# Graph layer on one core: the places of the edges computed in two parts, and fewer edge groups in the node loop

## The chip, the cores and the metric

The kernel runs on one core of one Trainium2 chip. Its time is device microseconds (us) of one execution. The comparison is between the kernel before and the changed kernel, both run whole.

## The reference

One graph layer with 6250 nodes of 256 values and 106250 edges, then a linear attention over the nodes, then a layer of 8 experts. Cut to what matters here:

```python
xn  = layernorm(x)                                   # 6250 x 256
msg = relu(concat(xn[src], xn[dst], edge_attr) @ W1.T + b1) @ W2.T + b2   # 106250 edges
agg = segment_sum(msg, src, 6250)                    # per source node
gnn = gru(agg @ W_ih.T + b_ih, xn @ W_hh.T + b_hh, xn)
q, k, v = split(xn @ Wqkv)                           # 8 heads of 32
mix = layernorm_gamma(((softmax(k, nodes).T @ v) applied to softmax(q, 32)) @ Wout)
x   = x + gnn + mix
x   = x + expert_of_each_row(layernorm(x))           # top-1 of 8 experts
```

## The kernel before

The program is a row of stages, each a block in which the five engines run their own lists and meet at its end: `prepare`, `nodes`, `edges`, `gru`, `routing`, `experts`, `combine`. The change touches `prepare` and `nodes`.

**prepare.** The edges are to be sorted by source tile (49 tiles, or buckets, of 128 nodes), so that the stage `edges` can add each tile's messages with matrix products. All 106240 edges but 10 stand as 128 partitions by 830 columns; column 831 holds the last 10. VectorE (DVE in the profile) counts each bucket (`count`, 49 passes over 831 columns), works out where each bucket starts, and then finds for each edge its slot in the sorted order: `place` runs once for each bucket `b`. Its scan (line 399) ranks the edges of the bucket, starting from `carry[:, b]`; `mask` (line 394) marks the edges of the next bucket; a predicated copy (line 405) puts the ranks into `pos` where the mask stands. Three instructions over 831 columns, 49 times. Pool (GpSimd) is idle meanwhile.

**nodes.** Here Pool scatters the edge rows to their slots in device memory (`sorted_d`). 83 groups of 10 columns (`STEP`) are to be scattered, each in four steps, with two buffers `ea[:, h]`:

- SyncE (SP) loads the edge attributes of a group (`load_edges`, line 483), after the scatters that last used the buffer have landed.
- DVE makes the rows (`make_rows`, lines 490 to 495): a cast, three small copies, a subtraction.
- Pool issues ten indirect DMAs (`scatter`, line 502).
- SP may then load the buffer again.

Beside this the other engines do the work of the nodes. In order: DVE computes mean and variance of all tiles (line 785); then the **node loop** handles 50 node tiles, two in a turn (j = 0 and 1): DVE normalizes both (line 805), TensorE (PE) transposes them and multiplies by the weights (lines 632, 642, 653), ScalarE (ACT) copies out q, v and k, DVE does the rest (lines 814 to 841), SP stores. In each of the two tiles, DVE's list has one `make_rows` ahead of the tile's own work, and SP's has one `load_edges` ahead of the tile's stores. So the node loop carries 50 groups. Then comes the **context loop** (25 turns, `load_v` on SP, line 567, and line 677 on PE), which carries 2 groups for every 3 turns while `MID` lasts, and the **output loop** (25 turns, lines 875 to 895), which carries 17 groups. Both sizes follow from constants: before, 2 groups ahead of the node loop, 50 in it, 14 in the context loop, 17 in the output loop.

All engines run their lists in order. What DVE waits for, everything behind it on DVE waits for too; the same holds of SP's list.

Of the kernel before, what the change touches and what calls it, by code (L numbers as in the profile page):

```python
# [25 lines left out]
ds = bass.ds  # L26

P = 128
# [18 lines left out]
MID = NS // 2 - 1 - NT // 2 - LATE  # L47
NGT = -(-((E + NB * (P - 1)) // P) // (2 * RING)) * 2 * RING
# [12 lines left out]
assert NS * STEP == EC and NB <= 64 and NGT <= 1024  # L61
assert NS % 2 == 1 and 0 < LATE * SPREAD < NT // 2 and 0 < MID * SPREAD <= NT // 2


# [74 lines left out]
def apart(s, eng):  # L139

    eng.sem_inc(s.carried, 1)  # L141
# [20 lines left out]


def prepare(nc, s, a):

    with ExitStack() as ctx:
        def sb(name, shape, dt=F32):
            return ctx.enter_context(nc.sbuf_tensor(name, shape, dt))
# [12 lines left out]
        tmp_i = sb("tmp_i", [P, EC + 1], I32)  # L181
        bkt = sb("bkt", [P, EC + 1], BF16)
        eqm = sb("eqm", [P, 2, EC + 1], BF16)
        ranks = sb("ranks", [P, 2, EC + 1])
        onesb = sb("onesb", [P, EC + 1], BF16)
        cnt = sb("cnt", [P, NB])
# [5 lines left out]
        incl = sb("incl", [P, NB])  # L192
        carry = sb("carry", [P, NB])
        inclT = sb("inclT", [NB, 1])
# [24 lines left out]
        with nc.Block() as block:  # L219
# [120 lines left out]
            def _(v):  # L340
# [51 lines left out]

                def mask(b, k):
                    ch.mark(v.tensor_scalar(eqm[:, k, :], bkt[:, :], s.iota_f[:, ds(b, 1)], None, ALU.is_equal))

                def place(b, k):

                    ch.all_but(1)
                    ch.mark(v.tensor_tensor_scan(ranks[:, k, :], onesb[:, :], eqm[:, k, :], carry[:, ds(b, 1)],
                                                 ALU.mult, ALU.add))  # L400
                    ch.all_but(1)
                    mask(b + 1, 1 - k)
                    ch.all_but(1)
                    apart(s, v)
                    ch.mark(v.copy_predicated(s.pos[:, :], eqm[:, k, :].bitcast(U16), ranks[:, k, :]))

                ch.mark(v.memset(s.pos[:, :], 0.0))
                mask(0, 0)
                ch.all_but(0)
                base = ch.n  # L410
                with v.Fori(0, NB // UNROLL) as i:
                    for k in range(UNROLL):
                        ch.n = base + (i * UNROLL + k) * 3
                        place(i * UNROLL + k, k % 2)
                ch.n = base + NB // UNROLL * UNROLL * 3
                for b in range(NB // UNROLL * UNROLL, NB):
                    place(b, b % 2)
                ch.all_but(0)
# [3 lines left out]
def nodes(nc, s, a):  # L422

    with ExitStack() as ctx:
# [80 lines left out]
        with nc.Block() as block:  # L505
# [25 lines left out]
            def _(sp):  # L531
# [10 lines left out]
                sp.dma_start(rem[0:EREM, 0:ED], a.edge_attr[EC * P:E, :]).then_inc(rem_in, 16)  # L542
                with sp.Fori(0, NT // 2) as i:
                    for j in range(2):
                        t = 2 * i + j
                        load_edges(sp, j, i + 1)
# [10 lines left out]
                        sp.dma_start(s.gh_d[one].rearrange("t p f -> p (t f)"), gh[:, j, :]).then_inc(gh_st[j], 16)  # L557
                for j in range(2):
                    sp.wait_ge(qv_st[j], 16 * NT + 32)
                    sp.wait_ge(gh_st[j], 8 * NT + 16)  # L560
# [8 lines left out]

                with sp.Fori(0, MID) as k:  # L570
                    for m in range(SPREAD):
                        if m < 2:
                            load_edges(sp, m, k + 1 + NT // 2)
                        load_v(SPREAD * k + m)
# [23 lines left out]
                def load_turn(k, first):  # L598
                    for m in range(SPREAD):
                        if m < 2:  # L600
                            load_edges(sp, m, k + 1 + NT // 2 + MID)
                        load_q(SPREAD * k + m + 1)
                        load_x(SPREAD * k + m, first and m == 0)
# [164 lines left out]
            def _(v):  # L768
                ch = Chain(v, s.v_step, s.v_steps)
                for h in range(2):  # L770
                    make_rows(v, h, 0)
                v.tensor_copy(rem[0:EREM, AT_DST:AT_ROW].bitcast(I32), s.dst_i[0:EREM, EC:EC + 1])
# [25 lines left out]
                base = ch.n  # L798
                with v.Fori(0, NT // 2) as i:
                    for j in range(2):  # L800
# [6 lines left out]
                    for j in range(2):  # L807
                        t = 2 * i + j
                        make_rows(v, j, i + 1)
                        ch.n = base + t * 8  # L810
# [30 lines left out]
                        v.tensor_tensor(qs[:, j, :].rearrange("p (h e) -> p h e", e=DH), qe_v,  # L841
                                        qred[:, 1, :].unsqueeze(2).to_broadcast([P, HEADS, DH]), ALU.mult).then_inc(qs_ok, 1)
                ch.n = base + NT * 8

# [8 lines left out]
                with v.Fori(0, MID) as i:  # L853
                    for h in range(2):
                        make_rows(v, h, i + 1 + NT // 2)

# [42 lines left out]

                with v.Fori(0, LATE) as k:  # L900
                    for m in range(SPREAD):
                        if m < 2:
                            make_rows(v, m, k + 1 + NT // 2 + MID)
                        output(SPREAD * k + m)
# [996 lines left out]
def build(nc, a):  # L1901
    with ExitStack() as ctx:
# [46 lines left out]
        with ExitStack() as graph:  # L1949
# [7 lines left out]
            with ExitStack() as early:  # L1957
# [8 lines left out]
                s.bhhb = eb("bhhb", [P, H3])  # L1966
                s.gammab = eb("gammab", [P, H])
                s.dst_i = eb("dst_i", [P, EC + 1], I32)
                s.pos = eb("pos", [P, EC + 1])
# [43 lines left out]
```

## Time and profile before

| | us |
|---|---|
| median of 3 runs | 3459.89 (3458.32 to 3463.04) |
| the profiled execution's own time | 3456.71 |
| its span, first to last instruction | 3455.0 |
| PE busy | 2427.9 (70% of the span) |
| DVE busy | 2006.0 (58%) |
| Pool busy | 1886.8 (55%) |
| `prepare` ends, first load of `nodes` is issued | 229.2 |
| node loop begins and ends | 258.3 to 929.6 |
| first gather of the stage `edges` | 1369.5 |

Of the span, the first 229 us belong to DVE almost alone. From there to about 1357 us Pool's scatters run. After that the profile is that of `edges` (PE 100% busy) and of the later stages, in which nothing is changed. The rows below are read so: start in us from the span's start, duration in us, engine, line, operation, result<-inputs, shape, and in brackets how long the engine was idle before it and what ended that.

### The profile page before, as it was taken

Reading aid. Unit: us, or ns where it says so; the run is one execution under the profiler, and the core shown is the slowest. Engines: PE = TensorE matmul, PEld = TensorE weight load, DVE = VectorE, ACT = ScalarE, POOL = GpSimd, SP = SyncE. Lnnn points to the kernel's source line nnn. Section 1 sums busy time; section 2 is a strip of 40 time slices with the busy share of each in tenths; the row PEclk is TensorE's granted clock in tenths of the full one; section 3 lists DMA queues with packets and bytes.
Section 4 is the critical chain, followed back from the end, with each engine's and each line's share of the span. In section 5 each row is a group of like instructions: output and inputs, shape, how many; then the busy total and the mean of one; then the engine's idle time right before and its main releaser. Section 6 shows DMA issues by size and latency. Waiting matters only on the chain. (4 is left out here: it accounts for less than half of the span.)

```text
span 3455.0 us, 56820 instructions
## 1 busy us (share of the span) xinstructions
PE 2427.9 (70%) x12745; PEld 1797.2 (52%) x12746; DVE 2006.0 (58%) x4659; ACT 1196.0 (35%) x2703; POOL 1886.8 (55%) x1922
## 2 busy tenths in 40 slices
PE   2006666666533542999999999999899871889880
PEld 1003333333333331888888888888644360777770
DVE  8994545545511444666667666666566653555654
ACT  1001111111122432444444444444366520555540
POOL 1027777777677676777777777777500005222215
PEclk7557787777756666999999999999999955999995
DMA  5214454454433554555555555555644412222205
GB/s 192 80 28 146 146 156 152 147 156 149 144 106 113 160 159 123 153 156 158 160 154 160 155 159 161 153 160 159 115 132 133 132 76 99 79 70 79 81 33 154
DMA packets 438516, 451.53 MB, mean 131 GB/s; under 512 B 153193, under 2 KB 375199, under 8 KB 437297
## 3 DMA queue, kind: packets, MB, share of 16 engines
q1 hardware_dynamic: 361335, 255.29, 25.1%
q0 software_dynamic: 77136, 195.69, 19.4%
q8 instruction: 21, 0.34, 0.0%
q14 instruction: 24, 0.20, 0.0%
HBM read 309.72 MB, written 152.03 MB: 134 GB/s over the span
## 5 line engine op out<-in xcount | busy, mean ns | idle before, releaser
L977 POOL DMA_INDIRECT qg<-q_tab,eb x880 | 845.4, 961 | 290.1 <-issue 227.2
L502 POOL DMA_INDIRECT sorted_d<-ea,slot_i x830 | 815.5, 983 | 309.3 <-issue 239.5
L1109 DVE TENSOR_TENSOR big_s<-big_s,bank 128x257 f32 x880 | 369.1, 419 | 271.7 <-PE bank L1016 257.4
L1061 ACT ACTIVATE r_full<-hq 128x512 f32<-128x512 f32 x440 | 277.8, 631 | 605.9 <-DVE hq L1102 605.9
L1016 PE MATMUL bank<-r_full,onehots 128*128 128x257 f32 x1760 | 458.7, 383 | 0.9 <-ACT r_full L1061 0.9
L1006 PE MATMUL bank<-big_p,ohT 128*128 x1760 | 347.7, 279 | 0.0
L1003 PE MATMUL bank<-w1c_high,eaT 128*128 128x256 f32 x880 | 322.4, 366 | 0.0
L1016 PEld LDWEIGHTS bank<-r_full,onehots 128*128 128x128 f32 x1760 | 303.1, 192 | 30.6 <-ACT r_full L1061 1.6
L1102 DVE TENSOR_TENSOR hq<-bank,qg 128x512 f32<-128x512 f32 x440 | 301.1, 684 | 13.1 <-DMA qg<-q_tab,eb 8.0
L993 PE MATMUL bank<-ident_r,onehots 128*128 128x128 f32 x880 | 249.0, 347 | 83.6 <-DVE onehots L1094 80.7
L490 DVE CAST ea<-ea 128x640 fp32r<-128x640 f32 x83 | 42.2, 508 | 453.8 <-DMA ea<-in_edge_attr 449.0
L632 PE MATMUL bank<-ident,xn 128*128 128x128 f32 x100 | 27.8, 433 | 372.4 <-DVE xn L805 372.4
L642 PE MATMUL bank<-fused_w,xnT 128*128 128x512 f32 x400 | 246.9, 775 | 34.8 <-ACT xnT L724 34.8
L1004 PE MATMUL bank<-w1c_low,eaT 128*128 128x256 f32 x880 | 246.9, 281 | 0.0
L1008 PE MATMUL bank<-p,ohT 128*128 x880 | 241.1, 274 | 0.0
L1094 DVE TENSOR_TENSOR onehots<-iota_f,eb 128x256 fp32r<-128x256 f32 x440 | 184.2, 419 | 83.0 <-DMA eb<-sorted_d 81.2
L632 PEld LDWEIGHTS bank<-ident,xn 128*128 128x128 f32 x100 | 17.1, 205 | 378.9 <-issue 378.2
L994 PE MATMUL bank<-ident,eb 128*128 128x128 f32 x880 | 201.9, 281 | 0.0
L993 PEld LDWEIGHTS bank<-ident_r,onehots 128*128 128x128 f32 x880 | 125.6, 143 | 130.7 <-ACT eaT L1056 55.8
L1806 POOL DMA_DIRECT2D y_d<-y x64 | 34.9, 549 | 277.9 <-DVE y L1777 277.7
L642 PEld LDWEIGHTS bank<-fused_w,xnT 128*128 128x128 f32 x400 | 96.2, 253 | 153.9 <-issue 109.1
L1003 PEld LDWEIGHTS bank<-w1c_high,eaT 128*128 128x128 f32 x880 | 170.2, 193 | 5.3
(292 smaller groups left out, 5243.6 us busy)
## 6 DMA issues: line engine op xcount, KB each, us to landing
eb<-sorted_d SPq DMA_DIRECT2D x110, 520.0 KB
ea<-in_edge_attr SPq DMA_DIRECT2D x83, 320.0 KB
gh_d<-gh SPq DMA_DIRECT2D x50, 384.0 KB
ght<-gh_d SPq DMA_DIRECT2D x50, 384.0 KB, 3.1
incoming<-in_L_ffn_w SPq DMA_DIRECT2D x16, 1024.0 KB, 5.1
qg<-q_tab,eb POOLq DMA_INDIRECT x880
sorted_d<-ea,slot_i POOLq DMA_INDIRECT x830
xt<-x_pad SPq DMA_DIRECT2D x102, 128.0 KB
```

Source lines behind the costliest of these rows:

```text
L502: g.indirect_dma_start(out=s.sorted_d, out_offset=OFF(ap=slot_i[:, h, j:j + 1], axis=0), in_=ea[:, h, j, :], in_offset=None).then_inc(scat ...
L642: last = nc.tensor.matmul(s.bank[bank][:, 0:right.shape[2]], xnT[:, j, c, :], right[:, c, :], start=c == 0, stop=c == 1)
L977: g.indirect_dma_start(out=qg[:, q, j, :], out_offset=None, in_=s.q_tab, in_offset=OFF(ap=eb[:, c, n % LOAD, j, AT_DST:AT_ROW].bitcast(I32 ...
L993: nc.tensor.transpose(bank[:, (2 + j) * P:(3 + j) * P].bitcast(F32R), onehots[:, n, j, :], ident_r[:, :])
L1003: nc.tensor.matmul(into, eaT[:, q, j, :], w1c_high[:, :], start=True, stop=False)
L1004: nc.tensor.matmul(into, eaT[:, q, j, :], w1c_low[:, :], start=False, stop=False)
L1006: nc.tensor.matmul(into, ohT[:, q, j, :], s.big_p[:, ds(block_of[j] * 2 * H + part * H, H)], start=False, stop=False)
L1008: last = nc.tensor.matmul(into, ohT[:, q, j, :], s.p3[:, ds(block_of[j] * H, H)], start=False, stop=True)
L1016: last = nc.tensor.matmul(s.bank[S_BANKS[n % 2][j]][:, 0:SW], onehots[:, n, j, :].bitcast(F32), r_full[:, n % 4, j, :], start=True, stop=True)
L1061: nc.scalar.activation(r_full[:, n % 4, :, 0:H], hq[:, n % 4, :, :], ACT.Relu).then_inc(r_ok, 1)
L1102: v.tensor_tensor(hq[:, n % 4, :, :].rearrange("p j f -> p (j f)"), s.bank[2 + b][:, :], qg[:, q, :, :].rearrange("p j f -> p (j f)"), ALU ...
L1109: v.tensor_tensor(rows, rows, s.bank[S_BANKS[n % 2][j]][:, 0:SW], ALU.add).then_inc(s_ok, 1)
```

## The change

`place` and `mask` become functions that take a range of columns. In `prepare` they now handle only columns 0 to 159 (`HEAD`), which are the first 16 groups (`EARLY`). So that the rest can go on from there, each bucket's last rank is copied into `carry` (one more instruction). The other 671 columns are placed in `nodes`, in a new loop ahead of the statistics and the node loop: in each of 8 turns (`T_NODE`) DVE makes the rows of two groups and places six buckets, three behind each group; the last bucket follows. SP's loads for these groups stand in a short loop of their own. The tiles for placing now lie in `s.p3`, which `nodes` fills only later.

So 16 groups are scattered ahead of the node loop, not 2. The node loop carries 38: `NODE_STEPS` gives both tiles of a turn a group, then only the first tile of the next, and so on by turns. The context loop carries 12, the output loop 17 as before.

```diff
+EARLY = 16
+HEAD = EARLY * STEP
+FOUR = NT // 8
+NODE_STEPS = ((0, 1), (2,), (3, 4), (5,))
+T_NODE = EARLY // 2
+T_TAIL = T_NODE + 3 * FOUR
+T_MID = T_TAIL + 1
-MID = NS // 2 - 1 - NT // 2 - LATE
+MID = NS // 2 - T_MID - LATE
...
+def place(s, v, ch, b, k, lo, hi, more):
+
+    bkt, eqm, ranks, onesb, carry = placing_tiles(s)
+    ch.all_but(1)
+    ch.mark(v.tensor_tensor_scan(ranks[:, k, lo:hi], onesb[:, lo:hi], eqm[:, k, lo:hi], carry[:, ds(b, 1)],
+                                 ALU.mult, ALU.add))
+    ch.all_but(1)
+    mask(s, v, ch, b + 1, 1 - k, lo, hi)
+    ch.all_but(1)
+    apart(s, v)
+    ch.mark(v.copy_predicated(s.pos[:, lo:hi], eqm[:, k, lo:hi].bitcast(U16), ranks[:, k, lo:hi]))
+    if more:
+        ch.mark(v.tensor_copy(carry[:, ds(b, 1)], ranks[:, k, hi - 1:hi]))
...
-                        place(i * UNROLL + k, k % 2)
+                        place(s, v, ch, i * UNROLL + k, k % 2, 0, HEAD, True)
...
+                with sp.Fori(1, T_NODE) as i:
+                    for h in range(2):
+                        load_edges(sp, h, i)
...
-                for h in range(2):
-                    make_rows(v, h, 0)
+                mask(s, v, ch, 0, 0, HEAD, EC + 1)
+                ch.all_but(0)
+                base = ch.n
+                with v.Fori(0, T_NODE) as i:
+                    for m in range(6):
+                        if m % 3 == 0:
+                            make_rows(v, m // 3, i)
+                        ch.n = base + (6 * i + m) * 3
+                        place(s, v, ch, 6 * i + m, m % 2, HEAD, EC + 1, False)
+                ch.n = base + 6 * T_NODE * 3
+                place(s, v, ch, NB - 1, 0, HEAD, EC + 1, False)
+                ch.all_but(0)
...
-                        make_rows(v, j, i + 1)
+                        if j < len(steps):
+                            make_rows(v, steps[j] % 2, turn + steps[j] // 2)
...
+                with v.Fori(0, FOUR) as k:
+                    for u in range(4):
+                        two_tiles(4 * k + u, T_NODE + 3 * k, NODE_STEPS[u])
+                two_tiles(4 * FOUR, T_TAIL, (0, 1))
```

What this does to the order of instructions is shown at three places. First DVE in `prepare`, one bucket's place. Before (a scan is printed as SCALAR_TENSOR_TENSOR):

```order
L399 SCALAR_TENSOR_TENSOR ranks<-onesb,carry,eqm 128x831
L100 REGISTER_ALU
L394 ISA
L394 TENSOR_SCALAR eqm<-bkt,iota_f 128x831
L100 REGISTER_ALU
L405 COPY_PREDICATED pos<-eqm,ranks 128x831
```

and now, where `p3` is the tile in which masks, ranks and ones lie:

```order
L191 SCALAR_TENSOR_TENSOR p3<-p3,carry 128x160
L108 REGISTER_ALU
L184 ISA
L184 TENSOR_SCALAR p3<-p3,iota_f 128x160
L108 REGISTER_ALU
L197 COPY_PREDICATED pos<-p3 128x160
L199 COPY carry<-p3 128x1
```

The same three instructions run over 160 columns, and a copy of one column is added.

Second, DVE at the head of `nodes`, in the new loop; there were no such rows before, only two `make_rows` without anything between them:

```order
L510 CAST ea<-ea 128x10x64
L511 ISA
L511 COPY ea<-dst_i 128x10
L512 ISA
L512 COPY ea<-rowl 128x10
L513 REGISTER_ALU
L513 COPY slot_i<-pos 128x10
L514 REGISTER_ALU
L515 TENSOR_TENSOR ea<-ea 128x10x64
L108 ISA
L191 ISA
L191 SCALAR_TENSOR_TENSOR p3<-p3,carry 128x671
```

Behind each group's rows stand three buckets' scan, mask and predicated copy over 671 columns, while Pool scatters the group.

Third, DVE in the node loop, where the first tile of a turn ends and the second begins. Before, in every turn:

```order
L839 TENSOR_SCALAR qred<-qred 128x8
L91 REGISTER_ALU
L841 TENSOR_TENSOR qs<-qe,qred 128x256
L490 CAST ea<-ea 128x10x64
L491 ISA
L491 COPY ea<-dst_i 128x10
```

Now, in every second turn of the 24 (in the others a cast of `ea` stands here as before):

```order
L881 TENSOR_SCALAR qred<-qred 128x8
L99 REGISTER_ALU
L883 TENSOR_TENSOR qs<-qe,qred 128x256
L856 TENSOR_TENSOR pf<-bank,b1b 128x256
L99 ISA
L858 TENSOR_REDUCE qred<-bank 128x8
```

The second tile's own work follows at once on the first's, with no edge rows to wait for.

## Rows read from the trace of the kernel before

**Rows 1.** Engines by stretch: `prepare`'s placing, then the node loop (PEclk: granted clock)

```profile
73.50:228.70 155.20, 0.00 (x0) 0.00 (x0) 154.77 (x149) 0.00 (x0) 0.00 (x0) 0.50 0.18 65
258.20:929.60 671.40, 444.80 (x1304) 240.43 (x1304) 340.53 (x951) 119.56 (x275) 488.15 (x497) 0.77 0.50 151
```

**Rows 2.** DVE by line in the placing: busy us, mean ns, idle

```profile
L399 DVE TENSOR_TENSOR_SCAN ranks<-onesb,carry,eqm 128x831 f32<-128x831 bf16 x49 | 95.0, 1939 | 0.4 <-DVE eqm L394 0.4
L405 DVE COPY_PREDICATED pos<-eqm,ranks 128x831 f32<-128x831 uint16 x49 | 52.9, 1080 | 0.0
L394 DVE TENSOR_SCALAR eqm<-bkt,iota_f 128x831 bf16<-128x831 bf16 x50 | 20.7, 415 | 0.0
```

**Rows 3.** Timeline, DVE: a scan over 49 columns

```profile
65.63 0.26 DVE L370 TENSOR_TENSOR_SCAN incl<-ones,tiles 128x49 f32<-128x49 f32 x1
```

**Rows 4.** Timeline: head of `nodes`, first load, first scatter, statistics, first normalized tile

```profile
229.23 1.05 SPq L483 DMA_DIRECT2D ea<-in_edge_attr  x2
235.52 1.39 POOL L502 DMA_INDIRECT sorted_d<-ea,slot_i  x1 [3.63 <-DVE ea L495]
...
258.27 0.74 DVE L805 TENSOR_SCALAR xn<-xt,mean,rstd 128x256 f32<-128x256 f32 x2 [1.11 <-issue]
```

**Rows 5.** Timeline: a group's first two scatters, and the cast for the group after

```profile
958.82 0.95 POOL L502 DMA_INDIRECT sorted_d<-ea,slot_i  x1 [0.30 <-issue]
960.08 0.96 POOL L502 DMA_INDIRECT sorted_d<-ea,slot_i  x1 [0.30 <-issue]
...
963.75 0.49 DVE L490 CAST ea<-ea 128x640 fp32r<-128x640 f32 x1 [17.43 <-DMA ea<-in_edge_attr]
```

**Rows 6.** Timeline: three indirect DMAs of Pool, each under an instruction of DVE

```profile
640.91 0.82 DVE L495 TENSOR_TENSOR ea<-ea 128x640 fp32r<-128x640 f32 x1
641.24 1.32 POOL L502 DMA_INDIRECT sorted_d<-ea,slot_i  x1 [0.31 <-issue]
...
929.43 13.35 DVE L847 TENSOR_REDUCE kmax<-big_s 128x1 f32<-128x6250 f32 x2
929.92 0.96 POOL L502 DMA_INDIRECT sorted_d<-ea,slot_i  x1 [0.30 <-issue]
...
1367.47 10.77 DVE L1081 MEMSET big_s<- 128x12850 f32 x1 [25.04 <-issue]
1369.54 9.70 POOL L977 DMA_INDIRECT qg<-q_tab,eb  x1 [11.61 <-DMA eb<-sorted_d]
```

**Rows 7.** Timeline: one turn of the node loop

```profile
608.11 0.73 DVE L805 TENSOR_SCALAR xn<-xt,mean,rstd 128x256 f32<-128x256 f32 x2 [0.26 <-issue]
...
611.16 6.44 PE L642 MATMUL bank<-fused_w,xnT 128*128 128x512 f32 x8 [1.39 <-ACT xnT L724]
...
620.91 3.60 PE L642 MATMUL bank<-fused_w,xnT 128*128 128x512 f32 x8
621.70 0.43 DVE L841 TENSOR_TENSOR qs<-qe,qred 128x256 f32<-128x256 f32 x1
624.35 2.74 PE L642 MATMUL bank<-whhT,xnT 128*128 128x512 f32 x8
627.45 0.49 DVE L490 CAST ea<-ea 128x640 fp32r<-128x640 f32 x1 [5.32 <-DMA ea<-in_edge_attr]
628.82 0.41 DVE L814 TENSOR_TENSOR pf<-bank,b1b 128x256 f32<-128x256 f32 x1
634.94 0.74 DVE L805 TENSOR_SCALAR xn<-xt,mean,rstd 128x256 f32<-128x256 f32 x2 [0.26 <-issue]
```

**Rows 8.** Timeline: context loop, SP's loads with groups, then PE's turns without

```profile
1087.45 0.39 SPq L483 DMA_DIRECT2D ea<-in_edge_attr  x1
1100.20 0.38 SPq L483 DMA_DIRECT2D ea<-in_edge_attr  x1
...
1111.88 0.71 PE L677 MATMUL bank<-gh,vt 128*128 128x129 f32 x4 [0.74 <-DMA gh<-v_d]
1115.48 0.71 PE L677 MATMUL bank<-gh,vt 128*128 128x129 f32 x4 [0.82 <-DMA gh<-v_d]
```

More of the change, by code:

```diff
@@ L62 @@
 assert NS % 2 == 1 and 0 < LATE * SPREAD < NT // 2 and 0 < MID * SPREAD <= NT // 2
+assert EARLY % 2 == 0 and NT == 8 * FOUR + 2 and 3 * EARLY == NB - 1
 class Shared:
@@ L161, in batch_norm_factors, with placing_tiles, mask @@
     ch.then(v.tensor_tensor(var, var, tmp, ALU.add))
+def placing_tiles(s):
+    C = EC + 2
+    bkt, onesb = s.p3[:, 0:EC + 1], s.p3[:, C:C + EC + 1]
+    eqm = s.p3[:, 2 * C:4 * C].rearrange("p (k n) -> p k n", k=2)[:, :, 0:EC + 1]
+    ranks = s.p3[:, 4 * C:8 * C].bitcast(F32).rearrange("p (k n) -> p k n", k=2)[:, :, 0:EC + 1]
+    return bkt, eqm, ranks, onesb, s.carry
+def mask(s, v, ch, b, k, lo, hi):
+    bkt, eqm, ranks, onesb, carry = placing_tiles(s)
+    ch.mark(v.tensor_scalar(eqm[:, k, lo:hi], bkt[:, lo:hi], s.iota_f[:, ds(b, 1)], None, ALU.is_equal))
+def place(s, v, ch, b, k, lo, hi, more):
+    bkt, eqm, ranks, onesb, carry = placing_tiles(s)
+    ch.all_but(1)
[8 more added lines that the diff above has]
+        ch.mark(v.tensor_copy(carry[:, ds(b, 1)], ranks[:, k, hi - 1:hi]))
 def prepare(nc, s, a):
@@ L181, in prepare @@
         tmp_i = sb("tmp_i", [P, EC + 1], I32)
[L182 to L185, printed above, removed]
+        bkt, eqm, ranks, onesb, carry = placing_tiles(s)
         cnt = sb("cnt", [P, NB])
@@ L192, in prepare @@
         incl = sb("incl", [P, NB])
-        carry = sb("carry", [P, NB])
         inclT = sb("inclT", [NB, 1])
@@ L390, in _ @@
                     ch.mark(v.tensor_scalar(s.blk_i[0:1, lo:hi], s.bank[5 + k][0:1, 0:hi - lo], float(NB - 1), None, ALU.min))
[L393 to L405, printed above, removed]
                 ch.mark(v.memset(s.pos[:, :], 0.0))
-                mask(0, 0)
+                mask(s, v, ch, 0, 0, 0, HEAD)
                 ch.all_but(0)
@@ L412, in _ @@
                     for k in range(UNROLL):
-                        ch.n = base + (i * UNROLL + k) * 3
-                        place(i * UNROLL + k, k % 2)
-                ch.n = base + NB // UNROLL * UNROLL * 3
+                        ch.n = base + (i * UNROLL + k) * 4
+                        place(s, v, ch, i * UNROLL + k, k % 2, 0, HEAD, True)
+                ch.n = base + NB // UNROLL * UNROLL * 4
                 for b in range(NB // UNROLL * UNROLL, NB):
-                    place(b, b % 2)
+                    place(s, v, ch, b, b % 2, 0, HEAD, True)
                 ch.all_but(0)
@@ L542, in _, with two_tiles @@
                 sp.dma_start(rem[0:EREM, 0:ED], a.edge_attr[EC * P:E, :]).then_inc(rem_in, 16)
-                with sp.Fori(0, NT // 2) as i:
+                with sp.Fori(1, T_NODE) as i:
+                    for h in range(2):
+                        load_edges(sp, h, i)
+                def two_tiles(i, turn, steps):
                     for j in range(2):
                         t = 2 * i + j
-                        load_edges(sp, j, i + 1)
+                        if j < len(steps):
+                            load_edges(sp, steps[j] % 2, turn + steps[j] // 2)
                         one = ds(t, 1)
@@ L557, in _ @@
                         sp.dma_start(s.gh_d[one].rearrange("t p f -> p (t f)"), gh[:, j, :]).then_inc(gh_st[j], 16)
+                with sp.Fori(0, FOUR) as k:
+                    for u in range(4):
+                        two_tiles(4 * k + u, T_NODE + 3 * k, NODE_STEPS[u])
+                two_tiles(4 * FOUR, T_TAIL, (0, 1))
                 for j in range(2):
@@ L798, in _, with two_tiles @@
                 base = ch.n
-                with v.Fori(0, NT // 2) as i:
+                def two_tiles(i, turn, steps):
                     for j in range(2):
@@ L842, in _ @@
                                         qred[:, 1, :].unsqueeze(2).to_broadcast([P, HEADS, DH]), ALU.mult).then_inc(qs_ok, 1)
+                with v.Fori(0, FOUR) as k:
+                    for u in range(4):
+                        two_tiles(4 * k + u, T_NODE + 3 * k, NODE_STEPS[u])
+                two_tiles(4 * FOUR, T_TAIL, (0, 1))
                 ch.n = base + NT * 8
@@ L854, in _ @@
                     for h in range(2):
-                        make_rows(v, h, i + 1 + NT // 2)
+                        make_rows(v, h, i + T_MID)
                 v.wait_ge(ctx_mm, NT + 2)
@@ L1967, in build @@
                 s.gammab = eb("gammab", [P, H])
+                s.carry = eb("carry", [P, NB])
                 s.dst_i = eb("dst_i", [P, EC + 1], I32)
```

7 lines of the change are left out of this document (4 added, 3 removed).

## The prediction

> **What bounds the kernel now.** I read the engines' busy time by stretch first, then the timeline at the places that the change touches. In `prepare`'s placing DVE is busy 154.77 of 155.20 us and no other engine works [rows 1], so each us saved there is a us of the kernel. From then on Pool has 83 groups of ten scatters. A scatter's pitch is 1.26 us [rows 5], so a group takes 12.6 us at best.
>
> The node loop is the surprise. It lasts 671.4 us for 50 groups [rows 1], that is 13.4 us a group and 26.83 us a turn (608.11 to 634.94 in [rows 7]), so Pool isn't its bound, though it is close. The chain runs through SP's order. SP loads the second tile's edges only after it has stored the first tile, DVE finishes the first tile at 622.13 and then waits 5.32 us for that load (cast at 627.45). Only then comes the second tile's own work, 6.1 us from 628.82 to 634.94 [rows 7]. The context loop, in contrast, is bound by Pool: two loads of groups lie 12.75 us apart, and turns without a group take 3.6 us [rows 8]. The output loop carries the same 17 groups before and after, and I leave it as it is.
>
> **The change, part by part.**
>
> *Opening.* A bucket's place takes 3.15 us: 155.2 less 0.8 for a memset, by 49. Its three instructions last 1.94, 0.42 and 1.08 us [rows 2], 3.44 together, so each starts about 0.1 before the last one ends. For 160 columns I scale the scan between 831 columns (1.94) and 49 (0.26 [rows 3]): 0.50. The mask and the predicated copy, with a fixed part of 0.16 (the small scan's 0.26 less its 49 columns), come to 0.21 and 0.34 (estimates). The added copy of one column is about that fixed part, 0.15. That is 1.20 less overlaps, plus register instructions that no longer hide: I take 1.0 a bucket, with 0.8 and 1.3 as bounds. The opening gets shorter by 49 x (3.15 - 1.0) = **105.4 us** (90.7 to 115).
>
> *The new stage ahead of the node loop.* Before, from the first edge load to the first normalized tile it is 29.0 us (229.23 to 258.27 [rows 4]): 6.3 to the first scatter, then 22.7 for the statistics. Now 16 groups and 49 places of 671 columns stand between. A place there takes 3.15 x 671/831 = 2.55 us. Without any conflict Pool sets the pace: DVE needs 1.4 for the rows (627.45 to 628.82 [rows 7]) and 7.65 for three places, less than 12.6. The last group's rows begin 4.9 us into the scatter of the group before it (958.82 to 963.75 [rows 5]). So 14 x 12.63 + 4.9 + 1.4 + four places 10.2 = 193.3 us.
>
> But there is a conflict, and the trace shows its law. At 640.91 DVE subtracts, with two inputs in SBUF; Pool's DMA that begins at 641.24 takes 1.32 instead of 0.96 us, and DVE ends at 641.73. Under a DVE reduction of one input and 6.7 us, Pool's takes 0.96. Under DVE's memset of 10.77 us it takes 9.70: it ends 1.0 us after the memset does, at 1378.24 [rows 6]. So such an instruction of DVE holds a DMA of Pool back until it ends, however long it is. The Trainium skill says the same of the engines ("GPSIMD Engine Reference", Key points): Pool shares its SBUF interfaces with VectorE, with contention from instructions in a two-port mode or with two SBUF inputs; the trace agrees (0.36 us in the first pair). By that rule the new stage is the dear one below, without it the 193.3.
>
> The scan reads two SBUF tensors (`onesb`, `eqm`), as the subtraction does, and so does the predicated copy. No row has Pool at work under either, so I bound it: no hold gives 12.6 us a group. With the hold, a scatter that was released at a scan's end lasts about 0.83 more and the next starts 0.30 later, 1.13 in all; but the next scan starts 0.2 + 0.8 = 1.0 after that end, so it catches the next scatter too. Pool then gets one scatter per place, 2.55 us, for the three places behind each group, and seven at 1.26: 7.65 + 8.84 + 0.2 for the rows' own holds = 16.7 us a group. In the first group DVE places without a break and Pool needs about 20. 20 + 13 x 16.7 + 4.9 + 1.4 + 10.2 = 253.6. I take the hold, since the subtraction with its two inputs is the nearest row. The stage costs 6.3 + 253.6 + 22.7 - 29.0 = **+253.6 us** (193.3 without the hold).
>
> *Node loop.* In 12 of 25 turns the second tile has no rows and no load. Its own work starts as soon as DVE is free at 622.1 and PE has the first product, whose matmuls begin at 620.91 and last 3.60 for two products: 622.9 instead of 628.82. PE's last product for it ends at 627.1 (624.35 + 2.74), which gives back 0.3. So such a turn takes 26.83 - 5.9 + 0.3 = 21.2 us, and 12 x 5.65 = **-67.8**. Pool needs 75.6 us for the six groups of four turns, which take 96: it is no bound. SP still loads the first tile's edges at the same point of its list, and those arrive before PE's product.
>
> *TensorE's clock.* In a turn the first tile's two products take 6.44 us and the second's 3.60 [rows 7]: the clock is at 1.2 GHz after PE's idle time and at 2.4 later, 0.77 of full speed over the loop [rows 1]. After a turn without second rows, PE is idle for about 2 us and not 8. If it then keeps 2.4 GHz, the next turn's first product comes 1.7 earlier, and 1.65 of it reach DVE: up to 20 us in 12 turns. If not, nothing. I take **-10**.
>
> *Context loop.* One cycle of 25.5 us (two groups and three turns) becomes three turns of 3.6 without groups: **-15** (0 to -18, the 0 if Pool is behind for another reason).
>
> *Sum.* -105.4 + 253.6 - 67.8 - 10 - 15 = +55.4. On the profiled execution (3456.7) that is 3512.1. The median of the runs stands 3.2 above it, so 3515.
>
> **The rivals.**
>
> *No hold under the scans.* For it: no row has a scan and a Pool DMA together, and a scan takes 2.3 ns a column, so it may leave the port half free. Against it: the 8.7 us of waiting under the memset didn't depend on how busy the port was. Then the stage costs 60.3 less, the sum is -4.9 and the time 3455, and with the clock kept, 3445. It decides from a group time of about 13.0 us downward: only there is the kernel faster than before. This is the case of the other sign.
>
> *Two scatters per place.* If DVE's next scan is itself held back by Pool by 0.15 us or more, the second scatter slips in ahead of it. Six scatters fit into three places, a group takes about 13.6: +14 on the last case, 3469.
>
> *The node loop gives nothing,* because another wait of 5 us takes the place of the load (the store of `xn`, or `xt`'s next load, which SP issues earlier now and not later). 3515 + 78 = 3593. Little speaks for it.
>
> **How the numbers follow.** The hold 0.70, no hold 0.18, two per place 0.08, no gain in the node loop 0.04. The likeliest case's own range is 3492 to 3540: the opening's bounds (-10, +15), the clock (10 either way), the stage by 8. For 8 times in 10 the range reaches down to the case without a hold and leaves out its lower part: 3450 to 3540. A measurement of this kernel can tell some 0.2%, 7 us, from no change. Faster by more than that (below 3453): 0.10, from the no-hold case with a cheap opening or the clock kept. Within it: 0.10, the rest of that case and some of the third. Slower: 0.80.
>
> **What would show it.** The opening right: first edge load near 124 us. The hold right: Pool's DMAs in the new stage last far over 0.96 us, with starts about 2.55 apart while DVE places, and 16.7 a group; the first normalized tile near 407, not 346. The node loop right: turns alternate between 26.8 (or 25.2 with the clock up) and 21.2, and DVE's wait for `ea` before the second tile is gone in every second one. The context loop right: 15 us shorter. The prediction is wrong if scatters keep their 1.26 pitch under scans; then the sign hangs on a few us of the opening.

## The result, and the profile of the changed kernel

The changed kernel takes 3537.57 us (median of 4 runs, 3533.62 to 3541.88), the kernel before 3459.94 in the same comparison (4 runs, 3458.32 to 3463.04). The ratio is 1.0224, with a 95% interval of 1.0206 to 1.0241: slower by 2.2%, or 78 us. The profiled execution took 3539.48 us, its span is 3537.7.

The stages by stretch, after. The columns are as in [rows 1]; the stretches are the opening's placing, the new stage up to the first normalized tile, the node loop, the context loop, the output loop, `edges`, and the stages behind it:

```profile
74.40:131.50 57.10, 0.00 (x0) 0.00 (x0) 52.72 (x196) 0.05 (x1) 0.00 (x0) 0.50 0.49 172
131.50:407.20 275.70, 0.00 (x0) 0.00 (x0) 170.82 (x293) 1.48 (x2) 215.39 (x166) 0.50 0.21 60
407.20:1019.90 612.70, 443.40 (x1304) 238.92 (x1304) 325.52 (x891) 119.86 (x275) 367.81 (x374) 0.79 0.47 146
1019.90:1215.20 195.30, 77.59 (x321) 61.64 (x322) 34.79 (x80) 54.05 (x156) 124.37 (x129) 0.57 0.37 107
1215.20:1442.20 227.00, 105.83 (x287) 72.12 (x285) 101.19 (x329) 82.19 (x121) 165.35 (x170) 0.61 0.53 157
1442.20:2570.70 1128.50, 1069.33 (x7877) 912.72 (x7877) 761.08 (x1751) 510.22 (x1314) 846.10 (x880) 0.98 0.56 154
2570.70:3537.70 967.00, 715.07 (x2893) 498.76 (x2891) 525.68 (x1198) 420.11 (x815) 211.85 (x185) 0.84 0.30 96
```

The last four stretches of the kernel before, for comparison (its first ones are [rows 1]):

```profile
929.40:1138.80 209.40, 77.16 (x321) 62.07 (x322) 38.11 (x90) 54.12 (x156) 143.71 (x149) 0.57 0.38 109
1138.80:1367.50 228.70, 100.89 (x286) 70.50 (x285) 101.09 (x330) 82.19 (x121) 167.27 (x170) 0.64 0.53 156
1367.50:2492.50 1125.00, 1071.63 (x7876) 915.01 (x7877) 760.64 (x1751) 509.40 (x1314) 844.48 (x879) 0.98 0.56 154
2492.50:3455.00 962.50, 714.91 (x2893) 498.71 (x2892) 525.71 (x1198) 420.26 (x815) 210.50 (x185) 0.85 0.30 96
```

So the 82.7 us between the two spans stand in these places (profiled executions):

| | before | after | difference | predicted |
|---|---|---|---|---|
| start to first edge load | 229.23 | 131.56 | -97.7 | -105.4 |
| first edge load to first normalized tile | 29.0 | 275.6 | +246.6 | +253.6 |
| node loop | 671.2 | 612.7 | -58.5 | -77.8 |
| context loop | 209.4 | 195.3 | -14.1 | -15 |
| output loop | 228.7 | 227.0 | -1.7 | 0 |
| `edges` and behind it | 2087.5 | 2095.5 | +8.0 | 0 |

**Opening.** DVE by line, after; these rows answer to [rows 2]:

```profile
L191 DVE TENSOR_TENSOR_SCAN p<-p,carry 128x160 f32<-128x160 bf16 x49 | 27.0, 551 | 4.2 <-DVE p L184 0.3 <-DVE carry L199 0.2
L197 DVE COPY_PREDICATED pos<-p 128x160 f32<-128x160 uint16 x49 | 16.7, 340 | 0.0
L184 DVE TENSOR_SCALAR p<-p,iota_f 128x160 bf16<-128x160 bf16 x49 | 11.5, 235 | 0.0
L199 DVE COPY carry<-p 128x1 f32 x48 | 7.0, 147 | 0.0
```

The four take 0.55, 0.34, 0.24 and 0.15 us, 1.27 together. A bucket takes 57.1 / 49 = 1.165: DVE is idle for 4.2 us ahead of the 49 scans, about 0.09 each.

**New stage.** Timeline after, at the first group's scatters; these rows answer to [rows 4] and [rows 6]:

```profile
131.56 1.05 SPq L503 DMA_DIRECT2D ea<-in_edge_attr  x2
137.72 1.49 POOL L522 DMA_INDIRECT sorted_d<-ea,slot_i  x1 [3.50 <-DVE ea L515]
...
139.36 1.60 DVE L191 TENSOR_TENSOR_SCAN p<-p,carry 128x671 f32<-128x671 bf16 x1
139.51 2.22 POOL L522 DMA_INDIRECT sorted_d<-ea,slot_i  x1 [0.31 <-issue]
...
141.96 1.60 DVE L191 TENSOR_TENSOR_SCAN p<-p,carry 128x671 f32<-128x671 bf16 x1
142.04 2.29 POOL L522 DMA_INDIRECT sorted_d<-ea,slot_i  x1 [0.30 <-issue]
...
407.23 0.74 DVE L846 TENSOR_SCALAR xn<-xt,mean,rstd 128x256 f32<-128x256 f32 x2 [1.13 <-issue]
```

Pool's DMA that begins 0.15 us into the scan ends at 141.73, that is 0.77 after the scan does (140.96). The next ends at 144.33, 0.77 after the next scan (143.56). One scatter starts for each place, 2.53 us apart and not 1.26. The page has the mean of all 830 scatters, 1048 ns after, where the kernel before had 983:

```profile
L522 POOL DMA_INDIRECT sorted_d<-ea,slot_i x830 | 870.0, 1048 | 427.3 <-issue 233.7
```

The first scatter of the second group comes 19.9 us behind that of the first, and the fourteen groups after the first take 231.6 us in all, 16.5 each in the mean (single ones 15.6 to 17.7).

**Node loop.** Timeline of DVE after: the third and the fourth turn of a round of four. The rows answer to [rows 7]; `qs` is the last instruction of a tile, `xn` the first of the next turn:

```profile
480.02 0.73 DVE L846 TENSOR_SCALAR xn<-xt,mean,rstd 128x256 f32<-128x256 f32 x2
485.25 0.49 DVE L510 CAST ea<-ea 128x640 fp32r<-128x640 f32 x1 [4.49 <-DMA ea<-in_edge_attr]
...
492.65 0.42 DVE L883 TENSOR_TENSOR qs<-qe,qred 128x256 f32<-128x256 f32 x1
493.75 0.42 DVE L856 TENSOR_TENSOR pf<-bank,b1b 128x256 f32<-128x256 f32 x1 [0.68 <-PE bank L672]
...
499.57 0.42 DVE L883 TENSOR_TENSOR qs<-qe,qred 128x256 f32<-128x256 f32 x1
503.00 0.74 DVE L846 TENSOR_SCALAR xn<-xt,mean,rstd 128x256 f32<-128x256 f32 x2 [3.01 <-issue]
```

The second tile begins 0.68 us after the first ends, where before it waited 5.32 for the load. But behind it DVE stands for 3.01 us ahead of `xn`, and nothing that the profile shows ended that wait ("issue"). This is at 503.00, where the four turns' code jumps back to its start. Turns with two groups take 26.3 to 26.7 us in the mean, the second turn of four 21.2, and the fourth 23.9 (but 21.1 the last time, when nothing jumps back). The queue of instructions (q14) has one packet in the node loop before, and 30 after, about five in each round of four turns. The lines are before and after:

```profile
q14 instruction: 1, 0.01, 0.0%
...
q14 instruction: 30, 0.25, 0.1%
```

### The profile page after: what moved, and what is told of

It reads as the page before. It is cut to its first block and busy times, and to the rows that moved or that the text cites. A ratio compares the mean times of both kernels' runs of the same rounds, so it can differ in the third digit from the quotient of the medians.

```text
span 3537.7 us, 57188 instructions
## 1 busy us (share of the span) xinstructions
PE 2429.7 (69%) x12745; PEld 1794.6 (51%) x12746; DVE 2034.7 (58%) x4856; ACT 1196.9 (34%) x2703; POOL 1944.2 (55%) x1922
## 5 line engine op out<-in xcount | busy, mean ns | idle before, releaser
L522 POOL DMA_INDIRECT sorted_d<-ea,slot_i x830 | 870.0, 1048 | 427.3 <-issue 233.7
L1051 PE MATMUL bank<-w1c_low,eaT 128*128 128x256 f32 x880 | 246.6, 280 | 0.0
```

Of the source, the lines that this page charges most:

```text
L522: g.indirect_dma_start(out=s.sorted_d, out_offset=OFF(ap=slot_i[:, h, j:j + 1], axis=0), in_=ea[:, h, j, :], in_offset=None).then_inc(scat ...
L1051: nc.tensor.matmul(into, eaT[:, q, j, :], w1c_low[:, :], start=False, stop=False)
```

## The experiments

All medians are of 4 to 6 runs; the kernel before stood at 3459.2 us beside the first four (7 runs) and at 3459.4 beside the last four (11 runs).

### The places back in the opening stage

```diff
-                mask(s, v, ch, 0, 0, 0, HEAD)
+                mask(s, v, ch, 0, 0, 0, EC + 1)
...
-                        place(s, v, ch, i * UNROLL + k, k % 2, 0, HEAD, True)
+                        place(s, v, ch, i * UNROLL + k, k % 2, 0, EC + 1, False)
...
-                    for m in range(6):
-                        if m % 3 == 0:
-                            make_rows(v, m // 3, i)
-                        ch.n = base + (6 * i + m) * 3
-                        place(s, v, ch, 6 * i + m, m % 2, HEAD, EC + 1, False)
...
+                    for m in range(2):
+                        make_rows(v, m, i)
```

> All 49 places go back into the opening stage over all 831 columns; everything else is as in the changed kernel: 16 groups scattered ahead of the node loop, 38 in it, 12 in the context loop. This leaves Pool alone with its 16 groups, with no scan on DVE beside them. Theory of the hold: a group ahead of the node loop takes 12.6 us instead of 16.5, and the time from the first edge load to the first normalized tile falls from 275.6 to about 207 us (6.3 to the first scatter, 14 x 12.63, 4.9, 1.4 for the rows and 22.7 for the statistics, less what DVE does not place at the end); the opening gets back its 97.7 us. Time near 3537 + 98 - 69 = 3566 us. Rival, Pool's scatters are slow there because of the DMA engines or of the short loop of loads: the group stays near 16.5 us, and the time is near 3625 us. Node loop as in the changed kernel (612.6 us) by both.

Measured: 3549.05 us (3536.83 to 3553.51), ratio to before 1.0262 (1.0239 to 1.0284). The stage up to the first normalized tile, and the node loop:

```profile
228.70:442.30 213.60, 0.00 (x0) 0.00 (x0) 42.87 (x146) 1.53 (x2) 157.92 (x166) 0.50 0.27 77
442.30:1023.40 581.10, 418.78 (x1304) 229.02 (x1304) 323.57 (x890) 120.28 (x275) 369.97 (x374) 0.86 0.50 153
```

One scatter of it, with DVE idle:

```profile
264.98 0.96 POOL L522 DMA_INDIRECT sorted_d<-ea,slot_i  x1 [0.30 <-issue]
```

Without places beside them a group takes 12.8 us and the stage 213.6, 62 less than the changed kernel's 275.7. Of the 62, about 10 are DVE's own four places behind the last group's rows, and 52 are the slower groups ahead of them. So the places are what slows the scatters, and the rival (16.5 us a group, from the DMA engines or the loop of loads) is out. The median is 17 us below the 3566 of the expectation. What I had not reckoned with is the second row: the node loop, whose instructions are the same as in the changed kernel, takes 581.1 us and not 612.7. Its instruction queue has 5 packets there, not 30. The profiled execution (3536.83 us, clock 0.827 over the whole) is the fastest of the four runs; the other three took 3545.8 to 3553.5 at a clock of 0.813 to 0.817. So the parts sum to less than the median, and the 581.1 is a reading of the best run.

### The scan's ones in PSUM

The scan reads its ones from a bank of PSUM, filled once; it then has one input in SBUF. `TWO_ONES` is the value whose 4 bytes are two ones in bf16. The predicated copy keeps its two inputs in SBUF.

```diff
-    ch.mark(v.tensor_tensor_scan(ranks[:, k, lo:hi], onesb[:, lo:hi], eqm[:, k, lo:hi], carry[:, ds(b, 1)],
+    ch.mark(v.tensor_tensor_scan(ranks[:, k, lo:hi], (s.ones_ps if s.in_psum else onesb)[:, lo:hi], eqm[:, k, lo:hi], carry[:, ds(b, 1)],
...
+                s.in_psum = True
+                s.ones_ps = s.bank[2][:, :].bitcast(BF16)[:, 0:EC + 1]
+                ch.mark(v.memset(s.bank[2][:, 0:EC // 2 + 1], TWO_ONES))
```

> One edit: in the new stage the scan reads its ones from a bank of PSUM instead of SBUF, so that it has one SBUF input. Masks and the predicated copy stay as they are. Theory of the hold (a Pool DMA waits for the end of a DVE instruction with two SBUF inputs or in a two-port mode, and the scan is the one that does the harm): Pool's DMAs start 1.26 us apart under the scans, a group takes about 13.1 us instead of 16.5, the last group's rows come 45 to 50 us earlier: 3537 - 48 = 3489 us (3484 to 3496). Rival, the predicated copy and the mask do as much of it: a group stays above 15 us and the time above 3515. Rival, Pool is slowed by how much DVE moves and not by single instructions: about half of the gain, 3513.

Measured: 3480.53 us (3478.96 to 3488.84), ratio 1.0067 (1.0044 to 1.009); against the changed kernel -57.0 (3489 was expected). Timeline at the same place as above:

```profile
139.53 1.60 DVE L192 TENSOR_TENSOR_SCAN p<-bank,carry,p 128x671 f32<-128x671 bf16 x1
140.76 0.96 POOL L523 DMA_INDIRECT sorted_d<-ea,slot_i  x1 [0.30 <-issue]
141.34 0.90 DVE L198 COPY_PREDICATED pos<-p 128x671 f32<-128x671 uint16 x1
142.02 1.02 POOL L523 DMA_INDIRECT sorted_d<-ea,slot_i  x1 [0.30 <-issue]
...
147.62 1.96 POOL L523 DMA_INDIRECT sorted_d<-ea,slot_i  x1 [0.30 <-issue]
147.90 0.89 DVE L198 COPY_PREDICATED pos<-p 128x671 f32<-128x671 uint16 x1
```

The scan takes 1.60 us as before, but the scatter that starts beside it (140.76 within 139.53 to 141.13) takes 0.96. A scatter that starts under, or just ahead of, the predicated copy is still held: 147.62 + 1.96 is 0.79 behind the copy's end at 148.79, and 142.02 + 1.02 is 0.80 behind the end at 142.24. A group takes 12.9 us, the first one 14.6, and the first normalized tile comes at 357.7 and not 407.2, 49.5 earlier. This settles what did the harm: beyond one fill of the bank, neither the number of instructions nor their length has changed, only where one input of the scan lies. The rivals, that the predicated copy and the mask do as much of it (a group above 15 us), or that it goes by how much VectorE moves (half of the gain), are out. The Trainium skill ("GPSIMD Engine Reference", Key points) names two SBUF inputs of a VectorE instruction as what contends with Pool; by that rule the input in PSUM should free the scatter, and the trace agrees (0.96 in place of 2.22 us).

The rest of the 57.0 us came mostly in the node loop, which no edit touches here, with its 30 packets and the wait at the jump as in the changed kernel:

```profile
357.70:962.30 604.60, 434.53 (x1304) 235.82 (x1304) 324.44 (x891) 119.87 (x275) 367.84 (x374) 0.81 0.48 147
```

It takes 604.6 us where the changed kernel's takes 612.7. So some 8 us of difference between two profiles' node loops need no edit in them.

### The node loop written out

```diff
-                with sp.Fori(0, FOUR) as k:
+                for k in range(FOUR):
...
-                with v.Fori(0, FOUR) as k:
+                for k in range(FOUR):
```

> The node loop's six passes of four turns are written out for VectorE and SyncE, with no loop; the instructions and waits are the same. In the changed kernel the turn that ends a pass takes 24.1 us where the same turn in the middle of a pass takes 21.2, with DVE idle 3.0 us ahead of the next pass, and the instruction queue moves 30 packets in the loop where it moved 1 before. Theory: the jump back over a long body has to fetch its instructions again, 2.9 us at each of five jumps: written out it is 5 x 2.9 = 14.5 us shorter, 3523 us. Rival, the 3 us come from the wait for xt or xn's store in that turn: no change, 3537. Rival, code that is never repeated must be fetched all the way and stalls at more places: slower, 3545 or more.

Measured: 3498.76 us (3495.04 to 3504.66), ratio 1.0118 (1.0097 to 1.0139); against the changed kernel -38.8. The wait of 3.01 us is gone and the fourth turn takes 20.7 us in the mean. The node loop of this kernel, and what its instruction queue carries:

```profile
408.80:981.40 572.60, 418.97 (x1304) 229.29 (x1304) 325.77 (x890) 120.19 (x275) 369.10 (x374) 0.84 0.52 155
```

```profile
q14 instruction: 13, 0.11, 0.1%
```

The gain is more than the wait at the jump, and more than expected (3523): five times 3 us are 15, and the loop is 40 shorter. The granted clock is 0.84 and not 0.79, and PE is busy for 419.0 and not 443.4 us with the same 1304 groups of matmuls: more of its work was done at 2.4 GHz.

### Statistics behind each early group

`statistics` holds the one instruction for a tile's mean and variance (line 825 of the changed kernel).

```diff
+                        if m % 3 == 2:
+                            for q in range(3):
+                                statistics(v, ch, 6 * i + m // 3 * 3 + q)
...
+                for t in range(6 * T_NODE, NT):
+                    statistics(v, ch, t)
```

> The 50 instructions for the statistics (16.5 us of DVE in a row) move from behind the last place into the new stage: three behind each group's three places, two are left behind. DVE is idle there some 7 us in each group of 16.5, and these instructions have one SBUF input, so they hold nothing back. Theory: the first normalized tile comes 15.8 us earlier, all else the same: 3537 - 16 = 3521 us. Rival, the stage's pace is set by DVE and not by Pool: each group gets 1 us longer and the gain is lost, 3537.

Measured: 3514.36 us (3509.99 to 3520.85), ratio 1.0157 (1.0133 to 1.0182); against the changed kernel -23.2. In the profile the first normalized tile comes 14.4 us earlier (392.8), while a group takes 16.4 as before. VectorE has the time beside Pool, and the scatter beside them takes its 0.96 us:

```profile
154.63 1.06 DVE L802 BATCH_NORM_STATS2 st_all<-big_p  x3
154.70 0.96 POOL L522 DMA_INDIRECT sorted_d<-ea,slot_i  x1 [0.30 <-issue]
```

Of the rest, 3.3 us came in the node loop and about 5 behind it. Neither is explained by the edit, and both lie within what runs of one kernel differ by here.

### The same instructions, 45 rows later in VectorE's program

Only VectorE's list changes, and only in where it lies.

```diff
-                with v.Fori(0, NT // 10) as i:
-                    for k in range(10):
-                        t = 10 * i + k
+                with v.Fori(0, NT // 25) as i:
+                    for k in range(25):
+                        t = 25 * i + k
```

> The changed kernel with one edit: the statistics loop ahead of the node loop takes 25 tiles in each of 2 turns, not 10 in each of 5. The work is the same; VectorE's node loop only stands 45 rows later in its program (its turn of four begins at row 302 and ends at row 588, where it was 257 and 543). Theory (fetch of instructions): in the changed kernel VectorE's jump back at the end of four turns lands on code that has to be fetched again, 30 packets of the instruction queue in the node loop (13 in e3_unrolled, 5 in e1_places_back, whose loop stands 61 rows earlier). Moved as here, the loop should cost as in e1_places_back: about 5 packets, the fourth turn 20.5 us and not 24.1, the others 0.3 to 1 us shorter as TensorE keeps its clock, node loop 581 to 585 us and not 612.6, the kernel 3508. Rival 1 (the jump itself and its register work are dear, wherever the code stands): 30 packets or not, the fourth turn stays at 24 and the kernel at 3537. Rival 2 (e1_places_back and e3_unrolled gained by the turns' own work only, not by the wait at the jump): the fourth turn falls to 21.2, the others stay, 3.0 x 6 = 18, 3520.

Measured: 3507.92 us (3501.96 to 3515.61), ratio 1.0148 (1.0128 to 1.0167); against the changed kernel -29.7. Its node loop, its instruction queue there, and the rows of DVE at the jump:

```profile
408.10:992.60 584.50, 424.93 (x1304) 231.65 (x1304) 323.59 (x890) 120.08 (x275) 369.70 (x374) 0.84 0.49 152
```

```profile
q14 instruction: 5, 0.04, 0.0%
```

```profile
499.84 0.42 DVE L883 TENSOR_TENSOR qs<-qe,qred 128x256 f32<-128x256 f32 x1
500.68 0.83 DVE L846 TENSOR_SCALAR xn<-xt,mean,rstd 128x256 f32<-128x256 f32 x2 [0.41 <-issue]
```

The wait at the jump is 0.41 us and not 3.01, the packets are 5 and not 30, and the loop takes 584.5 and not 612.7. A fourth turn with the jump behind it takes 20.8 us in place of 23.9; the first turn is 0.9 us shorter, the third 0.5 and the second 0.2 (means over the rounds), with the granted clock at 0.84. Both rivals (3537 and 3520 us) are out. So the jump with its register work costs about 0.4 us, and the other 2.6 come from where the code lies; the packets point to the fetch of code. Five times 2.6 are 13 of the 28 us. The other 15 came in the turns' own work with a higher clock in the profile, but up to 8 of them are within what two unedited loops differ by, and the clock doesn't tell the runs apart: over whole executions it is 0.816 to 0.828 in the four runs here and 0.815 to 0.818 in the changed kernel's, and the run at 0.816 took 3510.5 us. What share of the 15 the clock has is not settled.

The other engines' lists were the same to the row, so the 25 packets that are gone belonged to VectorE. The Trainium skill ("Runtime: NRT & Kernel Launch", Instruction fetch mechanics) says that instructions are fetched in blocks of 256, that an engine other than PE holds two blocks, and that a jump to a block it doesn't hold waits for its fetch. By that rule a loop of 286 rows lies in two or three blocks, as its place has it, and pays only when it lies in three. The traces fit it, with 30 packets at one place, 5 at the place 45 rows later and 5 at the one 61 rows earlier (the kernel with the places back); where the blocks begin no row shows, so that it was three and two is inferred.

### The three together

> The changed kernel with the three edits at once: the scan's ones in PSUM, the node loop written out, three tiles' statistics behind each early group's places. If the three gains stand on their own they add: 57.0 + 38.8 + 23.2 = 119.0 off 3537.6, 3418.6 us; group time 12.8, first normalized tile about 339, node loop 572. Rival 1: in a group of 12.8 us VectorE has 1.4 for the rows, 7.7 for three places and 1.0 for the statistics, so they fit; but if they make Pool wait (groups of 13.3), the gain of the statistics shrinks by 7: 3426. Rival 2: the written-out code of e3_unrolled gained only because the clock was up behind a long stage of Pool's; then 3435.

Its edits are the three above (ones in PSUM, node loop written out, statistics early). Measured: 3430.09 us (3422.38 to 3447.28), ratio to before 0.992 (0.9898 to 0.9942). It is faster than the kernel before, by 0.8%. Stage and node loop:

```profile
131.50:341.60 210.10, 0.00 (x0) 0.00 (x0) 170.79 (x294) 1.53 (x2) 157.94 (x164) 0.50 0.27 78
341.60:919.20 577.60, 427.68 (x1304) 232.85 (x1304) 326.23 (x891) 119.87 (x275) 373.10 (x377) 0.83 0.52 154
```

Groups take 12.8 us with the statistics behind them, so these fit. The first normalized tile comes 65.6 us earlier than in the changed kernel, where the two single gains, 49.5 and 14.4, make 63.9. The node loop is 5 us longer than in the kernel that was only written out. The sum of the single gains, 3418.6, lies below this kernel's interval (3424 to 3439 by the ratio). Its runs spread over 25 us, more than those of any other, and its later stages took 974 us in the profile against 967 in the changed kernel's. The profiled execution (3442.71) is itself 12.6 above the median, so these parts overstate. Where the 11 us went stays open.

### Twelve groups ahead of the node loop

The lines are against the kernel with the three together.

```diff
-EARLY = 16
+EARLY = 12
...
-                    for m in range(6):
-                        if m % 3 == 0:
-                            make_rows(v, m // 3, i)
+                    for m in range(8):
+                        if m % 4 == 0:
+                            make_rows(v, m // 4, i)
...
-                        if m % 3 == 2:
-                            for q in range(3):
-                                statistics(v, ch, 6 * i + m // 3 * 3 + q)
+                        if m % 4 == 3:
+                            for q in range(4):
+                                statistics(v, ch, 8 * i + m // 4 * 4 + q)
```

> e6_three_together with 12 groups ahead of the node loop in place of 16, four buckets placed and four tiles' statistics computed behind each; the opening stage places 120 columns, and the four groups go to the context loop (16 in place of 12). Four groups of 12.84 less: -51.4. VectorE now needs 1.4 + 4 x 2.72 + 1.4 = 13.7 us a group and sets the pace: +10. One more place behind the last group: +2.7. Opening: -6. Context loop: two cycles of 25.5 in place of turns of 10.8: +29.4. Sum -15: 3404 us if e6_three_together gives 3419. Rival: Pool isn't done with the extra groups when the context loop begins, or VectorE's part is longer than the sum: 3419 or more.

Measured: 3422.27 us (3417.86 to 3427.22), ratio to before 0.9897 (0.9882 to 0.9912), the fastest kernel of this study: 37 us below the kernel before and 115 below the changed one. Stage, node loop and context loop:

```profile
125.50:300.60 175.10, 0.00 (x0) 0.00 (x0) 170.51 (x274) 1.46 (x2) 129.01 (x126) 0.50 0.25 72
300.60:881.20 580.60, 431.06 (x1304) 233.84 (x1304) 325.79 (x891) 119.79 (x275) 367.97 (x374) 0.82 0.51 153
881.20:1106.20 225.00, 80.49 (x321) 65.92 (x322) 40.66 (x99) 54.40 (x156) 163.89 (x169) 0.55 0.38 110
```

The stage is now VectorE's: it is busy for 170.5 of 175.1 us. Against the three together, the first normalized tile comes 41.0 us earlier (expected 44.7), the context loop is 28.7 longer (expected 29.4), and the node loop 3.0 longer (expected the same). The medians differ by 7.8 where 15 was expected; 3422 lies in the range that the rival named (3419 or more).

### The kernel before with its node loop written out

```diff
-                with sp.Fori(0, NT // 2) as i:
+                for i in range(NT // 2):
...
-                with v.Fori(0, NT // 2) as i:
+                for i in range(NT // 2):
```

> The kernel before with its node loop written out on VectorE and SyncE. It has 1 packet of the instruction queue in its node loop, so there is no fetch to save. Theory (e3_unrolled gained by the fetch and the clock that went with it): at most the jump and its register work, under 0.25 us a turn, 3454 to 3460. Rival (writing out gains by itself, some 1.5 us in each of 25 turns): 3421.

Measured: 3438.02 us (3431.92 to 3441.73), ratio to before 0.9938 (0.9924 to 0.9951). Neither expectation holds: it gains 21.3 us, though there was no fetch to save. Its node loop, and what SP waited for in it; no row of this kind stands in the same view of the kernel before:

```profile
258.10:905.80 647.70, 433.67 (x1304) 237.26 (x1304) 337.05 (x951) 119.99 (x275) 491.44 (x494) 0.80 0.52 156
```

```profile
SPq L483 <- DMA sorted_d<-ea,slot_i: 25.9, 19, 1.9
```

A turn takes 25.9 us, not 26.8. SP now reaches its edge load before Pool has finished the buffer, 19 times between 400 and 900 us: the loop has come to the pace of Pool, whose two groups take about 26 us. VectorE and SP were written out together, so which of them gave the 0.9 us a turn is not told apart. It means that some 10 us of the written-out changed kernel's 38.8 come from the writing out itself, and not from the fetch: its median is 9.2 below that of the kernel with its code moved, and its node loop has 572.6 where that one has 584.5. The figure is rough, as the written-out loops of the three together and of the twelve groups take 577.6 and 580.6. It also means that the right yardstick for the best kernel is this one: of the 37 us by which the best kernel beats the kernel before, the writing out gives 21, and the placing in two parts with its repairs 15.7 (3422.3 against 3438.0).

## Why the prediction came out as it did

The sum was 3512.1 us for a profiled execution, and 3539.5 was measured: the forecast's 3515 is 22.6 us below the median. The sign is right, and the time lies inside the range of 3450 to 3540, but by only 2.4 us. The miss of 27.4 is, to 0.2, the sum of the terms' misses: opening +7.7, stage -7.0, node loop +19.3, context loop +0.9, output loop -1.7, later stages +8.0.

**The hold** was the step on which the sign rested, and it was right in its mechanism and nearly in its size. Pool got one scatter per place (2.2 to 2.3 us each), the first group took 19.9 us for the 20 predicted, the others 16.5 for 16.7. The first normalized tile came at 407.2 for "near 407", but that agreement is luck: an opening that took 7.7 us more than forecast and a stage that took 7.0 less cancel. The 7.0 are 3.2 of the thirteen even groups, 2.4 of the last group's rows (they begin 2.5 us into the scatter of the group before it, where 4.9 was taken) and 1.4 of the statistics behind the last place. The experiments with the places back and with the ones in PSUM show it from both sides: 12.8 and 12.9 us a group. What no experiment takes away is the predicated copy's own hold, which the prediction put beside the scan's; in the rows it costs some scatters up to 1 us, and a group is hardly longer for it (12.9 against 12.8 us, the first one 14.6 against 13.1). The rival without a hold named 12.6, and its decision point, 13.0 us a group; with the ones in PSUM a group is below that point and the kernel is still slower than before by 0.67%. The reasons are the next two terms: the sum without the hold was -4.9, and the opening and the node loop gave 7.7 and 19.3 us less than it had.

**The opening** gave 7.7 us less. The mis-sized term is the place over 160 columns, 1.165 us and not 1.0, inside its bounds of 0.8 and 1.3. The four durations were estimated within 0.05 us (1.20 predicted, 1.27 measured). I took 0.2 off for their overlaps, and the rows have 0.1: with instructions this short, the 0.09 us of idle time ahead of each scan takes the other half back.

**The node loop** is the step that failed: "So such a turn takes 26.83 - 5.9 + 0.3 = 21.2 us, and 12 x 5.65". It holds for the second turn of each four (21.2 measured). It doesn't for the fourth, with 23.9: the time of a turn was worked out from the loads, the products and VectorE's work, and left out the way back to the start of a loop that the change makes four times as long. The code moved by 45 rows shows that the place of the code was what undid the gain: there the loop takes 584.5 us, 86.7 less than before, where 77.8 were predicted. So without the fetch the loop gains more than the sum had, and the agreement with 77.8 isn't exact either. The clock belongs to the same step. I took 10 us for it. The changed kernel has 0.79 against 0.77 before and 443.4 us of PE's work against 444.8, so nearly nothing of it came. In the profiles of the three kernels with the wait at the jump (the changed one, ones in PSUM, early statistics) the loop's clock is 0.79 to 0.81 and PE's work 435 to 443 us; in the five changed kernels without it, 0.82 to 0.86 and 419 to 431. So the gain went with the wait. That the wait took it, by way of the clock, is argued and not shown, as said at the code moved by 45 rows.

**The context loop** came out as predicted, -14.1 for -15. **Behind it** 6 us are left that no step of mine has, and no run shows a cause. The profiled executions stand 3.2 below (before) and 1.9 above (after) their medians, so the pair overstates the difference of the medians by 5.1 us; in which stages that lies isn't shown.

## What to carry to other kernels

Before work of VectorE is laid beside Pool's DMAs, look at each of its instructions for a second input in SBUF: here one such operand made the scatters last until behind the scan's end, about 50 us in the whole, and putting a constant operand in PSUM took nearly all of it back at no cost to the scan. When a loop's body grows, look at the packets of the instruction queue inside it and at "issue" waits at its jump; here moving the code was worth 30 us, and writing the loop out 39. And compare a change with the kernel before after the same cheap edits to both: more than half of the final gain belonged to an edit that the kernel before could take too.

## What the runs showed of the hardware that was not expected

- A jump back over 286 rows of VectorE's code cost 3.01 us at one place of the program and 0.41 at another, 45 rows later; in the profile it is an "issue" wait with no releaser, and 30 packets of the instruction queue against 5.
- More than the wait's own length went with it: 5 x 2.6 us of it came with 28 us of loop in the profile, and 30 us of the median. TensorE's granted clock in the loop stood at 0.79 with it and at 0.84 without; a matmul of its products took 777 ns in the mean of 400 with it, and 730 without, as more of them ran at 1.2 GHz. How much of the loss is the clock's stays open, and so does whether the wait lowered it.
- A scan with its ones in PSUM takes the same 1.60 us as with both inputs in SBUF, and lets Pool's DMA through in 0.96 us.
- A predicated copy over 671 columns holds a DMA of Pool too, until about 0.8 us behind its end. Of a scan's hold the tail is 0.77.
